# The start of a Mamba-2 mixer: time steps, first G block and first unit placed ahead of the other B and C cells

**Profile.** The page is one execution under the profiler, slowest core; times in us unless marked ns, Lnnn a source line. Parts: engine busy times, 40 slices in busy tenths (PEclk is TensorE's granted clock), DMA queues, the critical chain, the costliest instruction groups (busy, mean ns, idle before and its releaser), DMA issues.

```text
span 1995.4 us, 34399 instructions
## 1 busy us (share of the span) xinstructions
PE 1885.5 (94%) x13044; PEld 1512.7 (76%) x13044; DVE 1372.4 (69%) x2196; ACT 689.0 (35%) x1111; POOL 530.7 (27%) x371
## 2 busy tenths in 40 slices
PE   0678999999999999999999999999889999999998
PEld 0556877788778877778778878778777888888886
DVE  8957888788788888888788888888643333333335
ACT  1754333333333333333333333333432111211114
POOL 6741333333333333333333333333100000000000
PEclk9998999999999999999999999999889999999999
DMA  1622111111111111111211211111000001000102
GB/s 42 141 65 68 48 51 55 48 50 49 55 51 49 50 50 45 59 50 38 63 52 38 61 50 43 61 49 33 11 22 22 22 22 32 22 22 22 32 1 85
DMA packets 52017, 91.10 MB, mean 46 GB/s; under 512 B 15760, under 2 KB 16656, under 8 KB 51728
## 3 DMA queue, kind: packets, MB, share of 16 engines
q1 hardware_dynamic: 51856, 88.90, 14.9%
HBM read 74.72 MB, written 5.77 MB: 40 GB/s over the span
## 4 chain that ended last, share of the span: by engine, by line
PE 90%; DVE 2%; issue 1%; ACT 1%; POOL 0%; ACTq 0%; DVEq 0%; POOLq 0%
PE pg L420 26%; PE po L1352 19%; PE ph L420 18%; PE trY L420 9%; PE po L1404 9%; PE trY L1337 4%; PE trY L1311 3%; PE po L420 1%; PE y L420 1%; PE ph L1220 1%; DVE BC L986 0%; DVE nm_st L937 0%; DVE acc L935 0%; PE y L1231 0%; ACT acc L722 0%
## 5 line engine op out<-in xcount | busy, mean ns | idle before, releaser
L1183 POOL TENSOR_TENSOR M<-Z,G 128x512 f32<-128x512 f32 x128 | 164.5, 1285 | 848.1 <-DVE Z L1033 848.1
L420 PE MATMUL pg<-hhi,whi 128*128 128x512 f32 x768 | 314.3, 409 | 3.9 <-DVE hlo L941 3.9
L420 PE MATMUL pg<-hhi,wlo 128*128 128x512 f32 x768 | 303.0, 395 | 0.0
L420 PE MATMUL pg<-hlo,whi 128*128 128x512 f32 x768 | 301.5, 393 | 0.0
L1052 DVE SCALAR_TENSOR_TENSOR cv<-ph,par_j,cv 128x506 f32<-128x506 f32 (+2 forms) x384 | 285.5, 743 | 10.5 <-ACT cv L822 1.4
L949 DVE TENSOR_TENSOR dec<-sg,trY 128x512 f32<-128x512 f32 x64 | 44.0, 688 | 278.7 <-PE trY L420 278.7
L420 PE MATMUL ph<-hhi,whi 128*128 128x512 f32 x512 | 201.8, 394 | 0.3 <-ACT eT L760 0.3
L420 PE MATMUL ph<-hhi,wlo 128*128 128x512 f32 x512 | 202.0, 395 | 0.0
L420 PE MATMUL ph<-hlo,whi 128*128 128x512 f32 x512 | 201.5, 394 | 0.0
L822 ACT ACTIVATE cv<-ph,par_j 128x512 f32<-128x512 f32 x128 | 99.6, 779 | 249.2 <-PE ph L420 249.0
L838 ACT ACTIVATE hs<-cv 128x512 f32<-128x512 f32 x128 | 80.8, 631 | 286.4 <-DVE cv L1052 286.4
(11 more groups left out here) (247 smaller groups left out, 3500.6 us busy)
## 6 DMA issues: line engine op xcount, KB each, us to landing
dec<-decay SPq DMA_DIRECT2D x256, 128.0 KB, 2.9
stage<-in_w_mix SPq DMA_DIRECT2D x32, 516.0 KB, 4.2
Vs<-V SPq DMA_DIRECT2D x64, 128.0 KB, 2.3
wost<-in_w_out SPq DMA_DIRECT2D x16, 512.0 KB, 3.9
stage<-in_w_ffn SPq DMA_DIRECT2D x16, 512.0 KB, 3.5
wost<-in_w_down SPq DMA_DIRECT2D x8, 512.0 KB, 3.6
out<-acc SPq DMA_DIRECT2D x3, 1024.0 KB, 4.2
x<-in_x SPq DMA_DIRECT2D x1, 1024.0 KB, 5.1
```

Of the source, the lines that this page charges most:

```text
L420: mm = nc.tensor.matmul(out, w_of(w, k), h_of(h, k), start=(k == 0 and n == 0), stop=(k == KE - 1 and n == 2))
L1183: tt(M[:], Z[:], g.G[:, CP * tb:CP * tb + CP, :].unsqueeze(1).to_broadcast([P, 2, CP, CHUNK]), ALU.mult).then_inc(s["M"], 1)
```

**Starting point.**

| what | value |
|---|---|
| time, median of 3 runs | 1994.84 us (1994.68 to 1996.45) |
| profiled execution: its own time, its span | 1997.17 us, 1995.4 us |
| TensorE busy over the span | 1885.5 us (94%) |
| VectorE, ScalarE, GpSimd busy | 1372.4, 689.0, 530.7 us |
| chain that ended last, TensorE's share | 90% |
| 120 to 130 us: TensorE busy of 10 us, granted clock | 6.20 us, 0.83 |
| 150 to 160 us | 5.48 us, 0.90 |
| 160 to 170 us | 10.00 us, 0.76 |
| 180 to 190 us | 7.33 us, 0.94 |
| 190 to 200 us | 10.00 us, 0.72 |
| 200 to 240 us, in each 10 us | 10.00 us, 1.00 |

**Computes.**

```python
h = tok(x)                                             # (8, 256, 512)
h = layernorm(h + mixer(h))
h = layernorm(h + ffn(h))

# mixer: 64 heads of 64, state 128, one group, chunks of 64 tokens
proj = h @ W_in.T
gate, h_BC, dt = proj[..., :4096], proj[..., 4096:8448], proj[..., 8448:]
h_BC = silu(conv_b + causal_conv4(h_BC, conv_w))       # hidden 4096, B 128, C 128
dt   = clip(softplus(dt + dt_bias), 0);  At = -exp(A_log) * dt
M    = (C @ B.T) * exp(segsum(At))                     # in each chunk: G times the decays
y    = M @ (hidden * dt) + (C, states, decays) + D * hidden
yf   = y * silu(gate)
out  = (norm_w * yf * rsqrt(mean(yf**2) + eps)) @ W_out.T
```

**Patch.**

- VectorE's chain from the time steps to `a` (the log decays) is put before the convolutions of cells 1 to 3 and has one operation rearranged; ScalarE's order follows.
- The first unit's two projections, its convolution, gates and scan go ahead of most cells. On VectorE its convolution stands after cell 2, its scan after cell 5.
- The cells use three banks in place of four, so a cell waits for the convolution of the cell three earlier. The four turned decays and the four blocks of G get banks of their own orders.
- The first G block is multiplied after cell 5's projection, the second to fourth among the second unit's projections; VectorE copies the last three after the second unit's convolution.
- TensorE's wait for the rounded identity (`identr`) moves from the start of the mixer to the loop.

The diff, cut to its core:

```diff
-        pb = [po[0][:], po[1][:], y[:], trY[:, 1, :]]
+        pb = [po[0][:], po[1][:], y[:]]
+        pd = [y[:], trY[:, 1, :], po[0][:], po[1][:]]
+        pG = [trY[:, 1, :], po[0][:], po[1][:], y[:]]
-        pe_t = [ph[0][:], pg[:]]
+        pe_t = [trY[:, 1, :], trY[:, 0, :]]
 ...
 # ScalarE
             take(0)
             ...                                   # two copies of the turned time steps
-            take(1)
             act.wait_ge(dcs["d"], 1)
             nc.scalar.activation(vals["ex"], vals["un"], ACT.Exp).then_inc(dcs["x"], 1)
-            take(2)
+            take(1)
             act.wait_ge(dcs["d"], 2)
             nc.scalar.activation(vals["ln"], vals["un"], ACT.Ln).then_inc(dcs["x"], 1)
             act.wait_ge(dcs["x"], 5)
             nc.scalar.activation(vals["z0"], vals["ln"], ACT.Exp, scale=-1.0).then_inc(dcs["x"], 1)
+            take(2)
+            first_split_w(1)
+            unit_input(0)
             take(3)
-            first_split_w(1)
-            take(4)
             act.wait_ge(dcs["d"], A_READY)
             nc.scalar.activation(vals["ex"], vals["a"], ACT.Exp).then_inc(dcs["x"], 1)
-            take(5)
             ...                                   # two Exp of the decay sums
+            for tb in range(NT):
+                decays_turned(tb)
+            silu_cells(0)
+            silu_cells(1)
+            take(4)
+            take(5)
+            unit_gates(0)
+            silu_cells(2)
+            silu_cells(3)
             take(6)
             take(7)
-            for n in range(2 * NT):
+            for n in range(4, 2 * NT):            # SiLU of the cells
 ...
 # VectorE
             dve.wait_ge(dcs["x"], 3)
             stt(vals["un"], vals["xb"], -1.0, vals["xb"], ALU.mult, ALU.min).then_inc(dcs["d"], 1)
-            conv(0)
             dve.wait_ge(dcs["x"], 4)
             ts(vals["un"], vals["ex"], 1.0, None, ALU.add).then_inc(dcs["d"], 1)
             dve.wait_ge(dcs["d"], 2)
             stt(vals["dt"], vals["un"], -1.0, vals["ex"], ALU.add, ALU.subtract).then_inc(dcs["d"], 1)
-            conv(1)
+            conv(0)
+            dve.wait_ge(dcs["x"], 5)
+            stt(vals["xb"], vals["xb"], 0.0, vals["ln"], ALU.max, ALU.add).then_inc(dcs["d"], 1)
             dve.wait_ge(dcs["x"], 6)
-            dve.wait_ge(dcs["d"], 3)
+            dve.wait_ge(dcs["d"], 4)
             tt(vals["dt"], vals["dt"], vals["z0"], ALU.mult).then_inc(dcs["d"], 1)
-            dve.wait_ge(dcs["d"], 4)
-            tt(vals["ln"], vals["ln"], vals["dt"], ALU.subtract).then_inc(dcs["d"], 1)
             dve.wait_ge(dcs["d"], 5)
-            stt(vals["dt"], vals["xb"], 0.0, vals["ln"], ALU.max, ALU.add).then_inc(dcs["d"], 1)
+            tt(vals["dt"], vals["xb"], vals["dt"], ALU.subtract).then_inc(dcs["d"], 1)
             ...                                   # a = max(dt, 0) * A
-            conv(2)
-            conv(3)
             ...                                   # packed: dt, two operations
+            conv(1)
             ...                                   # packed: decays, two operations
-            conv(4)
+            conv(2)
             dve.wait_ge(dcs["eT"], NT)
             nc.vector.memset(eT[:, :, :, :, 0], 0.0).then_inc(dcs["zero"], 1)
-            for n in range(5, 2 * NT):
+            unit_conv(0)
+            for n in range(3, 6):
                 conv(n)
+            take_products(0)
+            scan(0)
+            conv(6)
+            conv(7)
             for k in range(UNITS + 3):
                 ...                               # unit 0's scan and convolution left out here
+                if k == 1:                        # after unit_conv(1) and its wolo
+                    for n in range(1, NT):
+                        take_products(n)
-                if k == 0:
-                    for n in range(NT):
-                        ...                       # the four copies of G
 ...
 # TensorE
-            pe.wait_ge(f["identr"], 1)
             ...                                   # time steps, cell 0, time steps turned
-            for n in range(1, 6):
-                project_cells(n)
+            project_cells(1)
+            project_cells(2)
+            first_weights(pe, 0)
+            project(0, 0, input_bank(0)[:]).then_inc(s["Ah"], 1)
+            project(0, 1, pg[:]).then_inc(s["Ag"], 1)
+            project_cells(3)
             pe.wait_ge(dcs["d"], A_READY)
             ...                                   # two matmuls with the mask
+            pe.wait_ge(dcs["x"], 7)
+            for tb in range(NT):
+                turn_decays(tb)
+            project_cells(4)
+            project_cells(5)
+            cell_products(0)
             project_cells(6)
-            pe.wait_ge(dcs["x"], 7)
-            turn_decays(0)
-            turn_decays(1)
             project_cells(7)
-            turn_decays(2)
-            turn_decays(3)
+            pe.wait_ge(f["identr"], 1)
             for k in range(UNITS + 3):
                 ...                               # unit 0's projections left out; cell_products(1) after
                 ...                               # its transposes, (2) and (3) after unit 1's gate
```

More of the change, by code:

```diff
@@ L549, in cells_in @@
         def cells_in(n):
-            return pb[n % 4].rearrange("p (c h) -> p c h", c=2)
+            return pb[n % 3].rearrange("p (c h) -> p c h", c=2)
         def first_weights(eng, j):
@@ L756, in take, with silu_cells, unit_input, unit_gates @@
                                      bias=bpar[:, n % 2, 4:5], scale=bpar[:, n % 2, 3:4]).then_inc(bcs["cv0"], 1)
+            def silu_cells(n):
+                act.wait_ge(bcs["conv"], 3 * n + 3)
+                nc.scalar.activation(cells(n), cells(n), ACT.Silu).then_inc(bcs["bc"], 1)
+            def unit_input(k):
+                j = unit(k)[0]
+                act.wait_ge(s["Ah"], k + 1)
+                wait(act, s["conv"], 3 * k)
+                wait(act, s["hs"], k)
+                first_weights(act, j)
+                wait(act, s["par"], j - 1)
+                nc.scalar.activation(flat(cv[:]), input_bank(k)[:], ACT.Identity, bias=par[:, j % 4, 4:5],
+                                     scale=par[:, j % 4, 3:4]).then_inc(s["cv0"], 1)
+            def unit_gates(k):
+                act.wait_ge(s["conv"], 3 * k + 3)
+                wait(act, s["tr"], k - 1)
+                wait(act, s["y"], 3 * k - 3)
+                nc.scalar.activation(hs[:, k % 2, :], flat(cv[:]), ACT.Silu).then_inc(s["hs"], 1)
+                act.wait_ge(s["Ag"], k + 1)
+                nc.scalar.activation(sg[:, k % 2, :], pg[:], ACT.Silu).then_inc(s["sg"], 1)
             def decays_turned(tb):
@@ L768, in _ @@
                 act.wait_ge(dcs["pd"], tb + 1)
-                nc.scalar.activation(xT[:, tb], pb[(tb + 2) % 4][0:HEADS, :], ACT.Identity, bias=bias[:]).then_inc(dcs["xT"], 1)
+                nc.scalar.activation(xT[:, tb], pd[tb][0:HEADS, :], ACT.Identity, bias=bias[:]).then_inc(dcs["xT"], 1)
             act.wait_ge(bcs["in_par"], 16)
@@ L792, in _ @@
                 nc.scalar.activation(vals["z0"][:, 8 * n:8 * n + 8, :], pm[n], ACT.Exp).then_inc(dcs["x"], 1)
-            decays_turned(0)
-            decays_turned(1)
+            for tb in range(NT):
[7 more added lines that the diff above has]
+            silu_cells(3)
             take(6)
-            decays_turned(2)
-            decays_turned(3)
             take(7)
-            for n in range(2 * NT):
-                act.wait_ge(bcs["conv"], 3 * n + 3)
-                nc.scalar.activation(cells(n), cells(n), ACT.Silu).then_inc(bcs["bc"], 1)
+            for n in range(4, 2 * NT):
+                silu_cells(n)
             for k in range(UNITS + 2):
@@ L816, in _ @@
                     j, pair = unit(k)[0], k // PAIR
[L817 to L823, removed]
+                    if k:
+                        unit_input(k)
                     if split_at(k) < NJ:
@@ L834, in _ @@
                                              scale=par[:, j % 4, 5:6]).then_inc(s["wohi"], 1)
[L835 to L840, removed]
+                    if k:
+                        unit_gates(k)
                 if k == NORM_AT:
@@ L989, in _, with scan, unit_conv, take_products @@
             by_head = lambda x: x.rearrange("p (t c) (j h) -> p j t c h", t=NT, h=2)
+            def scan(v):
+                j, tb = unit(v)
+                scales = dtz[:, j // 2 % 2, j % 2, :, tb, :]
+                dve.wait_ge(s["dtz"], 32 * (j // 2) + 32)
+                wait(dve, s["Z"], v)
+                nc.vector.tensor_copy(one[:, :, 0], scales[:, 1]).then_inc(s["one"], 1)
+                dve.wait_ge(s[f"dec{v % 2}"], 32 * (v // 2) + 32)
+                wait(dve, s["M"], v)
+                dve.wait_ge(s["one"], v + 1)
+                nc.vector.tensor_tensor_scan(Z[:].rearrange("p h c l -> p (h c l)"), dec[:, v % 2, :],
```

(58 more changed lines are left out.)

**Outcome.** Run time stayed within half a per cent, down by 0.17%.

The changed kernel takes 1991.72 us (median of 20 runs, 1989.96 to 1994.62) against 1995.18 us for the kernel before on the same chip: a ratio of 0.9983 with a 95% interval of 0.9977 to 0.9989, that is 3.46 us. The profiled execution of it took 1992.12 us, with a span of 1990.3 us.

A forecast was written before the change was run, and what follows sets the result against it. TensorE has no gap from about 190 us, so the end moves with the first Y, set by VectorE: 183.8 instead of 189.2 us, 5.4 us earlier. Forecast 1989.4 us, range 1986.5 to 1993.2.

The forecast's parts named there:

- VectorE's queue sets the first Y, and the end moves with it: First unit's Y, 189.2 us before: VectorE was to set its start, at about 183.8 us, 5.4 us earlier, the end following.
- `a` would be ready at 153.5 us, 5.3 us earlier: Time steps' chain: without a 2.3 us convolution ahead and with three last operations instead of four, `a` comes at about 153.5 us.
- some slowing: GpSimd's weight split slowing the chain to `a`; counted into the estimate of 153.5 us, without a figure of its own.
- VectorE then works 30.2 us without a break until the first Y: VectorE after `a`: packing, cells, unit convolutions, weight halves, G copies, scan and Hdt, together 30.2 us, so Y starts at 183.8 us.
- the second unit's convolution ahead of the gate is paid for by former waits: VectorE ahead of the first Y: this convolution costs what VectorE's and M's former waits give back.
- TensorE would stand 3 to 4 us before Y and the low clock behind it would remain: TensorE ahead of the first Y: still a wait of some 3 to 4 us, with the low clock just after it.
- the turned decays' pauses could cost the clock and make it slower: TensorE, four cell projections: matmuls at 0.43 instead of 0.23 us, about 9.6 us, giving about 1999 us; chance of slower 0.05.

**Why the prediction came out as it did.**

**Main cause.** The first unit's Y starts when VectorE is through its queue, and the units behind move with it. From the first operation of the time steps' chain to that Y the kernel before took 47.96 us and the changed one 44.30. VectorE's waits in it fell from 8.3 to 2.4 us, and 1.3 us between its last gating operation and Y went (M had stood there). Against that, 2.9 us of the second unit's convolution and low weight half and 0.6 us for Hdt (the scaled inputs of the first unit) came to stand ahead of the gate. That is 5.8 + 1.3 - 2.9 - 0.6 = 3.6 us; the time fell by 3.46 us (ratio 0.9983, 0.9977 to 0.9989).

That the two agree so closely is partly luck, as the traces show two smaller gains besides. TensorE's gap ahead of the mixer's start fell from 4.08 to 3.73 us, as the wait for the rounded identity was moved from there. And the second Y followed the first by 8.81 instead of 9.61 us, as 7 matmuls ran slow between them instead of 12; so the last unit's Y, 1262.30 us behind the chain's start before and 1257.84 after, came 4.46 us sooner. But the profiled execution before took 1997.17 us, 2 us above the median of its kernel, and it is not known how often its clock falls there.

- **That VectorE's queue sets the first Y, and the end moves with it: right, as far as the traces can tell.** With the last G copies put ahead of the second unit's convolution, 2.88 us of work left the queue, the stretch shortened by 2.88 us, the last unit's Y came 2.5 us sooner behind the chain's start, and the kernel took 1989.4 us. What lies behind that Y took 589.7 to 592.9 us in eight profiled executions, whether the kernel had the change or not. With 16 useless matmuls (3.9 us) on TensorE just ahead of the first Y the stretch did not change at all.
- **That `a` would be ready at 153.5 us, 5.3 us earlier: this is the step that failed, by its size.** It was ready at 155.64 us, 3.2 us earlier. Of the 2.1 us that are missing, 0.8 us are chance: this execution began the chain later, as 14 of its first matmuls ran slow against 8 before. The rest is the chain's length, which fell from 17.53 to 13.60 us, that is by 3.9 us. The operation that makes `a` took 3.31 us because GpSimd's weight split (2.92 us) ran beside it; with the split moved away it took 1.23 us. The prediction had counted in "some slowing", without a figure, and all of these 2.1 us fell on the last step. The overlap was not new: before, the same split (2.86 us) lay beside the operation just ahead, which took 3.25 us. Without it, `a` came 2.1 us sooner but the first Y only 1.0 us, as VectorE then waited for the exponentials.
- **That VectorE then works 30.2 us without a break until the first Y: nearly.** From `a` to Y were 30.7 us, among them a wait of 1.3 us for ScalarE, which rounds the output weights only behind the last SiLU of the cells.
- **That the second unit's convolution ahead of the gate is paid for by former waits: right, but it hid the larger gain.** Behind `a` the stretch is 30.4 us before and 30.7 after. The last copies of G put ahead of that convolution took another 2.9 us out of it, and 2.3 us off the median.
- **That TensorE would stand 3 to 4 us before Y and the low clock behind it would remain: right, with a longer wait.** TensorE waited 4.68 us and ran the next projection's first half at 0.63 us a matmul; in the run with that hole filled the second Y followed 2.0 us sooner.
- **That the turned decays' pauses could cost the clock and make it slower: it did not happen.** The pauses were 0.60 and 0.29 us, and the granted clock was 1.00 from 150 to 180 us.

So 1991.72 us lies in the range of 1986.5 to 1993.2, but above the likeliest 1989.4, and the outcome is a gain of 0.17%, not of over 0.2%.

What the change consists of is less settled than its sum. The chain put first alone gave 2.3 us of the stretch (1993.5 us), useless matmuls in TensorE's wait for `a` alone 2.2 us (1993.4 us), and both together 2.3 us (1993.2 us): each shortens VectorE's waits, and together they meet the next one. The earlier `a` is the chain's order alone: with it `a` was ready 13.68 us behind the chain's start, against 13.60 in the change. The last 1.4 us of the stretch (1.0 us up to the last unit's Y) came only with the first unit moved ahead, the banks and the G products rearranged; which of these three gives it was not tried apart, and the intervals of the chain alone and of the change overlap. With the chain alone six of 11 executions, with a mean granted clock of 0.992 or 0.993, took 1991.35 to 1993.47 us, the other five, at 0.989 to 0.991, 1993.99 to 1996.76.

On the overlap of VectorE and GpSimd: the Trainium skill, SBUF — State Buffer, section "Who interferes with whom", says that a VectorE instruction with two SBUF inputs contends with a GpSimd instruction that reads SBUF. The traces agree: 3.31 against 1.23 us for the same operation with and without GpSimd's split beside it, while a cell's convolution, which reads one operand from PSUM, kept its 2.30 us beside the split in its later place (2.39 us).

**What to carry to other kernels.**

In a start-up stage where one engine's queue is the gate, write down its waits and the work that stands ahead of the gate, and treat them as one sum: here an earlier chain and a filled wait on another engine drew on the same waits and did not add, while work taken out of the queue ahead of the gate counted in full. Before moving a unit ahead, look at what its work pushes behind the gate; here the copies of three small blocks, placed behind a convolution, cost 2.9 us of the stretch, and the whole change brought 3.7. And keep GpSimd's large operations away from the one VectorE operation that others wait for.

**What the runs showed of the hardware.**

- The clock after a wait was not the same each time. Behind a wait of 2.67 us ahead of the first Y the kernel before ran 12 matmuls slow (0.57 to 0.79 us); behind 2.68 us the three kernels made from it ran them at the full clock (the line at 187.30 us below is of the one with the chain alone). Behind 3.41, 4.39, 4.52 and 4.68 us the clock was low each time, behind 1.03 and 1.82 us it was full. Ahead of the last unit's Y the wait was 2.10 us in the changed kernel, and its 32 matmuls took 1.14 us; it was 2.11 us with the chain alone, and they took 0.69 (the second line below), though the matmuls behind them ran slow there too.

```profile
187.30 0.50 PE L420 MATMUL ph<-hhi,whi 128*128 128x512 f32 x1
...
1399.92 0.69 PE L1338 MATMUL trY<-M,Hdt 64*64 64x64 f32 x32 [2.11 <-POOL M L1183]
```

- The start of the mixer ran 7 to 14 matmuls slow in eight profiled executions, so the chain began between 140.83 and 142.04 us. The Trainium skill, TensorE: Matmul & The Clock Gate, section "What's actually happening", says that the number of slow matmuls at a start varies from run to run for the same kernel; the traces agree as far as different kernels with the same start can show it.
- The times of one kernel spread by more than that. Of 22 executions of the kernel before, the two with a mean granted clock of 0.988 took 1996.6 us and the two with 0.992 took 1993.6 us; but of the changed kernel's 20 the four with 0.992 took 1989.96 to 1994.41 us. In the eight profiled executions the start of the chain differs by 1.2 us and what lies behind the last unit's Y by 3.2 us (589.7 to 592.9). There the granted clock falls again, to 0.66 before and 0.68 after at 1420 to 1430 us. A difference of 3 us between two kernels is no larger than that, so the stretch in the trace tells them apart better than single times.
